# Four graph layers in one pipeline: gates as three float32r products, rows of q and k in two halves, another order of steps

## What was changed

`w_gru` is split once into a high float32r part and the rest, and moves from a tile of its own into the ring `pr`, which is free until the first exponentials. Per graph, the three inputs of the gates (`t_hT`, `nmp_T`, `xconv_T`) get a high part by ScalarE and a low part by GpSimd; `xconv_T` uses the tiles of the convolution's input for that. Each gate product becomes three. To make room, `v_lap` shares a tile with `gcn_pre`, `nmp_T` with `y_T`, and `msg` is written over `emb`. q and k are written to DRAM part by part, and loaded back for heads 0 to 3 and 4 to 7 apart, each half with semaphores of its own. Nearly all slots get other numbers.

More of the change, by code:

```diff
@@ L60 @@
[L60 to L66, removed]
-    conv2=(35, 37, 37, 38, 38, 38, 39, 41, 44, 46, 65, 66, 71, 72, 73, 83, 89),
+    max=(0, 1, 4, 11, 21, 29, 34, 38, 42, 43, 44, 46, 48, 50, 52, 57),
+    take=(0, 0, 1, 2, 4, 7, 11, 16, 25, 26, 37, 47, 47, 51, 52, 56),
+    scores=(47, 49, 51, 53, 55, 61, 71, 72, 74, 78, 81, 86, 91, 93, 96, 98),
+    exp=(58, 58, 63, 63, 64, 69, 70, 73, 74, 75, 80, 81, 82, 85, 86, 87),
@@ L68 @@
+    probs=(49, 51, 55, 60, 70, 71, 74, 75, 77, 85, 85, 93, 98, 99, 99, 99),
+    use=(69, 70, 71, 71, 78, 78, 82, 85, 95, 95, 97, 97, 97, 97, 99, 99),
+    qpart=(74, 78, 81),
+    kpart=(74, 80, 85),
+    qrest=(79, 87),
+    krest=(79, 92),
+    agg=(23, 26, 27, 30),
+    lap=(48, 50, 51, 54),
+    colsum=(39, 39, 40, 41),
+    conv2=(40, 40, 41, 41, 41, 41, 41, 41, 42, 43, 46, 61, 66, 70, 71, 72, 87),
     dist=(42, 44),
-    near=(44, 50),
-    mask=(63, 63, 64, 65),
-    nmp=(61, 61, 61, 63),
+    near=(53, 54),
@@ L155, in build @@
         w_emb = sb("w_emb", [P, D + NSE])
-        w_gru = sb("w_gru", [P, 3, 3 * D])
+        w_gruh = sb("w_gruh", [P, 3, 3 * D], F32R)
+        w_grul = sb("w_grul", [P, 3, 3 * D], F32R)
         w_conv2h = sb("w_conv2h", [P, TAPS, D], F32R)
@@ L192, in build @@
         u_scaled = sb("u_scaled", [P, NT, D])
-        v_lap = sb("v_lap", [P, NT, D])
+        v_lap = gcn_pre
         pre = sb("pre", [P, NT, D])
@@ L222, in build @@
         t_hT = sb("t_hT", [P, N])
+        t_high = sb("t_high", [P, N], F32R)
+        t_low = sb("t_low", [P, N], F32R)
         conv_h = sb("conv_h", [P, N + 2 * PAD], F32R)
@@ L225, in build @@
         emb = sb("emb", [P, NT, D + NSE])
-        msg = sb("msg", [P, NT, D])
         s_rest = sb("s_rest", [P, 2, NT, NSE])
@@ L237, in build @@
         near = sb("near", [P, NT, N])
-        nmp_T = sb("nmp_T", [P, N])
+        nmp_high = sb("nmp_high", [P, N], F32R)
+        nmp_low = sb("nmp_low", [P, N], F32R)
         y_T = sb("y_T", [P, N])
+        nmp_T = y_T
         xconv_T = sb("xconv_T", [P, N])
@@ L248, in build @@
         w_conv2 = pr[:, :, :, :].rearrange("p a b n -> p (a b n)")[:, 0:TAPS * D].rearrange("p (k n) -> p k n", n=D)
+        w_gru = pr[:, :, :, :].rearrange("p a b n -> p (a b n)")[:, TAPS * D:(TAPS + 9) * D].rearrange(
+            "p (k n) -> p k n", n=3 * D)
         q_dram = nc.dram_tensor("q_dram", [2, 3, P, N], BF16).ap()
@@ L315, in build @@
         s_ks = sem("k_split")
[L316 to L319, removed]
+        s_qd = [sem("q_written0"), sem("q_written1"), sem("q_written2")]
+        s_kd = [sem("k_written0"), sem("k_written1"), sem("k_written2")]
+        s_qst = [[sem(f"q_stacked{half}{group}") for group in range(2)] for half in range(2)]
+        s_kst = [[sem(f"k_stacked{half}{group}") for group in range(2)] for half in range(2)]
         s_mp = sem("max_scores")
@@ L344, in build @@
         s_thT = sem("t_hT_ready")
+        s_tsp = sem("t_hT_high")
+        s_tl = sem("t_hT_low")
         s_c1 = sem("conv1_product")
@@ L359, in build @@
         s_nmp = sem("nmp_ready")
+        s_nl = sem("nmp_low")
         s_cs = sem("conv_summed")
         s_xc = sem("xconv_ready")
+        s_xl = sem("xconv_low")
         s_gr = sem("gate_r_product")
@@ L446, in iteration @@
                 if front:
[L447 to L450, removed]
+                    for part in range(2):
+                        write_parts(front, part)
                     wait_alone(sp, s_ep, (front - 2).count(2 * EXPS, 2 * EXPS), s_passed_sp)
[L453 to L462, removed]
+                    load_rows(front, 0, 0)
[4 more added lines that the diff above has]
+                        load_rows(front, part, 1)
             pipeline(sp, iteration)
@@ L577, in fold_parameters @@
                 dve.tensor_tensor(w_conv2l[:, :, :], w_conv2, w_conv2h[:, :, :].bitcast(F32), ALU.subtract).then_inc(s_bn, 1)
+                dve.tensor_copy(w_gruh[:, :, :], w_gru).then_inc(s_bnv, 1)
+                dve.wait_ge(s_bnv, 8)
+                dve.tensor_tensor(w_grul[:, :, :], w_gru, w_gruh[:, :, :].bitcast(F32), ALU.subtract).then_inc(s_bn, 1)
             def norm_stats(src, stat, mom, s_stat, s_mom, value):
@@ L743, in iteration @@
                             dve.wait_ge(s_embp, tail.count(1, 1))
+                            wait(dve, s_np, tail.count(1))
                             dve.tensor_tensor(emb[:, :, :], p_e4[:, :, 0:D + NSE],
@@ L836, in iteration @@
                     if slot == 0 and is_first(att):
-                        act.wait_ge(s_bn, 3)
+                        act.wait_ge(s_bn, 4)
                         act.wait_ge(s_late_const, N_LATE_CONST)
@@ L905, in iteration @@
                             act.wait_ge(s_qp, front.count(3, j + 1))
-                            if j == 0:
-                                wait(act, s_qd, front.count(16))
+                            wait(act, s_qd[j], front.count(16))
                             act.activation(q_part[:, j, :], p_f[:, 1, :], ACT.Copy).then_inc(s_qs, 1)
@@ L910, in iteration @@
                             act.wait_ge(s_kp, front.count(3, j + 1))
-                            if j == 0:
-                                wait(act, s_kd, front.count(16))
+                            wait(act, s_kd[j], front.count(16))
                             act.activation(k_part[:, j, :], p_f[:, 0, :], ACT.Copy).then_inc(s_ks, 1)
@@ L924, in iteration @@
                             act.wait_ge(s_yTp, tail.count(1, 1))
+                            wait(act, s_nl, tail.count(1))
                             act.activation(y_T[:, :], p_exp[:, 0, :], ACT.Copy).then_inc(s_yT, 1)
@@ L940, in iteration @@
                             act.wait_ge(s_emb, tail.count(1, 1))
-                            wait(act, s_np, tail.count(1))
-                            act.activation(msg[:, :, :], emb[:, :, 0:D], ACT.Relu).then_inc(s_msg, 1)
+                            act.activation(emb[:, :, 0:D], emb[:, :, 0:D], ACT.Relu).then_inc(s_msg, 1)
                         if at == SLOT["copyE"]:
@@ L1024, in iteration @@
                     if slot == 0 and is_first(att):
-                        pe.wait_ge(s_bn, 3)
+                        pe.wait_ge(s_bn, 4)
                         pe.wait_ge(s_tail_weights, 16 * N_TAIL_WEIGHTS)
@@ L1030, in iteration @@
                         for k in due(slot, "max"):
+                            if k % 8 == 0:
+                                pe.wait_ge(s_qst[att.par][k // 8], att.loads() * SPLITS)
+                                pe.wait_ge(s_kst[att.par][k // 8], att.loads() * SPLITS)
                             if k == 0:
-                                pe.wait_ge(s_qst[att.par], att.loads() * SPLITS)
-                                pe.wait_ge(s_kst[att.par], att.loads() * SPLITS)
                                 wait(pe, s_mpart, (att - 1).count(10, 6))
@@ L1180, in iteration @@
                                 wait(pe, s_hn, tail.count(1))
-                            mm = pe.matmul(p_out[:, :], msg[:, t, :], near[:, t, :], start=(t == 0),
+                            mm = pe.matmul(p_out[:, :], emb[:, t, 0:D], near[:, t, :], start=(t == 0),
                                            stop=(t == NT - 1))
@@ L1186, in gate @@
                         def gate(dst, cols, rows_in):
-                            for n, (k, rhs) in enumerate(rows_in):
-                                last = pe.matmul(dst, w_gru[:, k, cols * D:cols * D + D], rhs[:, :], start=(n == 0),
-                                                 stop=(n == len(rows_in) - 1))
+                            terms = [(w, k, part) for k, high, low in rows_in
[3 more added lines that the diff above has]
+                                                 stop=(n == len(terms) - 1))
                             return last
                         def gate_inputs():
-                            pe.wait_ge(s_nmp, tail.count(1, 1))
-                            pe.wait_ge(s_xc, tail.count(1, 1))
-                        x_parts = [(1, nmp_T), (0, xconv_T)]
+                            pe.wait_ge(s_tl, tail.count(1, 1))
+                            pe.wait_ge(s_nl, tail.count(1, 1))
+                            pe.wait_ge(s_xl, tail.count(1, 1))
+                        t_parts = [(2, t_high[:, :], t_low[:, :])]
+                        x_parts = [(1, nmp_high[:, :], nmp_low[:, :]),
+                                   (0, conv_h[:, PAD:PAD + N], conv_l[:, PAD:PAD + N])]
                         if at == SLOT["grur"]:
@@ L1200, in iteration @@
                                 pe.wait_ge(s_oT, newest_tail.count(2, 2))
-                            gate(p_out[:, :], 0, [(2, t_hT)] + x_parts).then_inc(s_gr, 1)
+                            gate(p_out[:, :], 0, t_parts + x_parts).then_inc(s_gr, 1)
                         if at == SLOT["gruz"]:
                             gate_inputs()
-                            gate(p_conv[:, :], 1, [(2, t_hT)] + x_parts).then_inc(s_gz, 1)
```

(3 more changed lines are left out.)

## The computation

```
q, k, v = split_heads(h @ Wq.T), split_heads(h @ Wk.T), split_heads(h @ Wv.T)
scores = einsum('bhqd,bhkd->bhqk', q, k) / sqrt(16) + log(adj + 1e-6)
out = softmax(scores) @ v
...
x_conv = relu(bn(conv17(relu(bn(conv1(h))))) + h)
x_nmp = einsum('bnm,bmd->bnd', exp(-dist) * adj, relu(h @ w_msg.T + b_msg))
gi = concat([x_conv, x_nmp]) @ w_ih.T + b_ih
gh = h @ w_hh.T + b_hh
r = sigmoid(gi_r + gh_r); z = sigmoid(gi_z + gh_z)
n = tanh(gi_n + r * gh_n)
x = x + (1 - z) * n + z * h
```

## Baseline

| what | before |
| --- | --- |
| time, median of 3 runs | 1373.19 us (1368.91 to 1373.54) |
| the profiled execution's own time | 1374.17 us |
| its span | 1372.4 us |
| TensorE busy (matmul) | 1181.4 us, 86% |
| VectorE busy | 1012.6 us, 74% |
| ScalarE busy | 805.1 us, 59% |
| GpSimd busy | 301.8 us, 22% |
| chain that ended last, by engine | PE 47%, DVE 35%, ACT 8%, issue 5% |

### One profiled run, no edit

One profiled execution on the slowest core, in us unless ns is written; L12 is line 12 of the kernel. 1 busy time (PEld: TensorE's weight loads), 2 busy tenths in 40 slices (PEclk: granted clock), 3 DMA queues, 4 the chain that ended last, 5 costly groups with the idle time before them and its releaser, 6 DMA issues.

```text
span 1372.4 us, 17822 instructions
## 1 busy us (share of the span) xinstructions
PE 1181.4 (86%) x5840; PEld 656.6 (48%) x5840; DVE 1012.6 (74%) x2441; ACT 805.1 (59%) x1553; POOL 301.8 (22%) x342
## 2 busy tenths in 40 slices
PE   2446899898989999898989999898989999898876
PEld 2223364555545464545545453645545453644343
DVE  1337587988979696988879696988879696976741
ACT  2225558484756657584856667584857667572522
POOL 4202031311404031311304031312303031300101
PEclk9667799999999999999999999999999999998989
DMA  4050604224060605123050606033060606041100
GB/s 119 1 107 1 139 1 73 75 43 97 10 138 9 139 9 95 52 52 88 22 127 9 139 9 121 26 57 83 31 117 9 138 9 131 9 64 37 39 8 8
DMA packets 82477, 83.76 MB, mean 61 GB/s; under 512 B 8144, under 2 KB 66000, under 8 KB 82384
## 3 DMA queue, kind: packets, MB, share of 16 engines
q1 hardware_dynamic: 82384, 82.61, 28.3%
HBM read 65.42 MB, written 16.78 MB: 60 GB/s over the span
## 4 chain that ended last, share of the span: by engine, by line
PE 47%; DVE 35%; ACT 8%; issue 5%; DMA 2%; POOL 2%; SPq 1%; POOLq 0%; DVEq 0%; ACTq 0%
DVE maxes L599 13%; PE p_out L1018 7%; PE p_exp L1005 6%; PE p_max L997 4%; PE p_conv L1188 3%; PE p_out L1188 3%; ACT pr L832 3%; PE p_f L1094 3%; PE p_out L1181 3%; DVE f_stat L582 2%; PE p_f L1086 2%; DVE pr L623 2%; PE p_conv L1156 2%; PE p_conv L1157 2%; PE p_conv L1158 2%
## 5 line engine op out<-in xcount | busy, mean ns | idle before, releaser
L599 DVE TENSOR_REDUCE maxes<-p_max 128x1 f32<-128x512 f32 x512 | 326.0, 680 | 127.1 <-PE p_max L997 126.4
L623 DVE SCALAR_TENSOR_TENSOR pr<-adj_T,pr 128x1024 f32<-128x1024 f32 x256 | 302.6, 1218 | 20.3 <-ACT pr L832 20.2
L832 ACT ACTIVATE pr<-p_exp 128x512 f32<-128x512 f32 x512 | 277.6, 596 | 60.7 <-PE p_exp L1005 57.5
L997 PE MATMUL p_max<-k_st,q_st 96*128 96x512 bf16 x512 | 175.0, 398 | 51.6 <-DVE maxes L599 30.6
L1005 PE MATMUL p_exp<-q_st,k_st 99*128 99x512 bf16 x512 | 167.8, 386 | 17.6 <-ACT pr L832 14.8
L1018 PE MATMUL p_out<-pr,vals 128*32 128x512 f32 x1024 | 137.6, 613 | 3.0 <-ACT o_T L848 3.0
L1156 PE MATMUL p_conv<-conv_h,w_conv2h 128*128 128x512 f32 x272 | 131.9, 485 | 3.4 <-DVE conv_l L740 3.4
L997 PEld LDWEIGHTS p_max<-k_st,q_st 96*128 96x128 bf16 x512 | 49.0, 99 | 139.3 <-DVE maxes L599 93.9
L506 POOL TENSOR_SCALAR t_var<-t_mom 128x4 f32<-128x4 f32 x16 | 3.7, 230 | 491.3 <-DVE t_mom L586 491.3
L1005 PEld LDWEIGHTS p_exp<-q_st,k_st 99*128 99x128 bf16 x512 | 45.9, 98 | 134.2 <-ACT pr L832 101.6
L1157 PE MATMUL p_conv<-conv_h,w_conv2l 128*128 128x512 f32 x272 | 108.4, 399 | 0.0
(11 more groups left out here) (178 smaller groups left out, 2000.2 us busy)
## 6 DMA issues: line engine op xcount, KB each, us to landing
adj_T<-adj_t SPq DMA_DIRECT2D x16, 1024.0 KB, 8.0
mask_T<-adj_t SPq DMA_DIRECT2D x16, 1024.0 KB, 10.5
q_st<-q_dram SPq DMA_DIRECT2D x96, 128.0 KB, 4.8
k_st<-k_dram SPq DMA_DIRECT2D x96, 128.0 KB, 8.0
q_dram<-q_part SPq DMA_DIRECT2D x16, 384.0 KB, 2.6
k_dram<-k_part SPq DMA_DIRECT2D x16, 384.0 KB, 3.1
x_in<-x SPq DMA_DIRECT2D x16, 256.0 KB, 9.2
out<-x SPq DMA_DIRECT2D x16, 256.0 KB, 2.4
```

The source lines that it names most:

```text
L599: dve.tensor_reduce(maxes[:, h, 2 * half + b:2 * half + b + 1], p_max[:, b, :], AX.X, ALU.max).then_inc(s_mx, 1)
L623: dve.scalar_tensor_tensor(out=pr[:, r, :, :], in0=adj_T[:, att.par, t, :].unsqueeze(1).to_broadcast([P, 2, N]), scalar=ADJ_EPS, in1=pr[:, ...
L832: act.activation(pr[:, k % RING, b, :], p_exp[:, b, :], ACT.Exp).then_inc(s_e, 1)
L997: pe.matmul(p_max[:, b, :], q_st[0:SCORE_ROWS, att.par, h, qb * P:qb * P + P], k_st[0:SCORE_ROWS, att.par, h, :], start=True, stop=True).t ...
```

## Measured

New time over old: 0.950, so faster.

The changed kernel takes 1304.06 us (median of 4, 1300.48 to 1308.36), the kernel before 1373.32 us in the same comparison: ratio 0.950, 95% interval 0.947 to 0.954.

What follows compares the result with a forecast made beforehand. TensorE was taken to bound the kernel; 1373 - 21 (gates) - 5 (loads) - 5 (idle time) + 2 (drain) = 1344 us, with a range of 1315 to 1366 us.

Steps and rivals of the forecast that it cites:

- TensorE bounds: Steady stretch: of 76.6 us per graph TensorE is busy 71.0, leaving 5.6 us spread over many short waits.
- Gates, 21 us forecast: Nine gate products per graph on TensorE go from 7.7 to 6.4 us: 1.3 us less, 21 us over 16 graphs.
- The late chain before the gate: Last tap, VectorE's sum, two relus, GpSimd's subtraction, then the gate; expected to be covered by TensorE's other products.
- Loads by four heads matter once, while the pipeline fills: Loads of q and k: half of a 128 KB load, begun once a part is written, gives some 5 us once.
- 5 us from idle time: New order of the steps, not costed step by step: 5 us taken from idle time.
- A longer drain, 2 us: End of the execution, while the pipeline drains: 2 us more from the longer chain.
- The way to slower that was named (1403 us): Late chain before the gate not covered: 3.2 us open per graph against 1.3 saved, 30 us more; slower given 0.07.

## Looking back

### Why the prediction was right in direction and short in size

The main cause of the measured 69 us is that the new order and the halved loads of q and k work together, graph after graph, in the steady stretch. With both, and the gates left as float32, the kernel takes 1316.1 us, 57 us less than before. The loads alone take 1365.0 us (7 us less), the order alone 1485.7 us (113 us more). With halved loads the new order starts the scores of a graph 9.3 us after the last remainder of k (the product that makes the third of its three parts), where the old one left 16.0. Whole loads need the longer time: with them, the new order leaves TensorE waiting 8.3 to 10.6 us ahead of the first score of every graph but the first, and the changed kernel with whole loads takes 1481.1 us. In the old order they were just in time (from the third graph on a wait of 1.2 us at most, 0.3 on average), so that halving them freed nothing there.

- **TensorE bounds, with some 5.6 us of pauses a graph: right.** After the change it is still the busiest engine, 68.3 us of a period of 72.1 with 4 us of pauses, but VectorE is closer, with 63.4 us for 62.9.
- **Gates, 21 us forecast: right in mechanism, mis-sized.** On TensorE the forecast 1.3 us a graph is there: nine matmuls in 2.2 us for three products that took 2.6. In the kernel they are worth 12 us (1316.1 to 1304.1), 0.7 us a graph. The forecast priced the subtractions on GpSimd alone and put their effect on VectorE at nothing. In most graphs one of VectorE's 16 largest steps takes 2.2 us instead of 1.2 beside one subtraction, and another 1.43 beside a second, 1.0 us a graph on average; that this is what takes the rest back was not tested by itself. The Trainium skill ("SBUF — State Buffer", Who interferes with whom) states that a VectorE instruction with two SBUF inputs contends with a GpSimd instruction that reads SBUF; these numbers (1.2 us alone, 2.2 beside a subtraction) agree.
- **The late chain before the gate is covered: right.** In the whole execution of the changed kernel the gates wait once, 3.6 us, for GpSimd's late subtraction. In the old order, with places of my choice for the new steps, the same gate waited 2.5 us or more in every graph, and the kernel took 1431.6 us.
- **"Loads by four heads matter once, while the pipeline fills": the step that failed.** It priced the loads by the kernel before, whose order let the first score come just when whole loads had landed, so that hardly a wait for them showed. For that order it holds: the halved loads alone gave 7 us. But the forecast was for the new order, and there whole loads cost 177 us, 11 us a graph (1481.1 against 1304.1).
- **The new order, "5 us from idle time": mis-sized for the same cause.** Loads and order were put at 10 us together and give 57. The period fell from 76.6 to 72.9 us with the same products; TensorE's pauses account for 1.9 us of it and its busy time for 1.8, spread over many products. The pauses that went are mostly waits on ScalarE: with float32 gates, new order and halved loads, TensorE waits 0.9 us in the whole execution for `y_T` (17.3 in the kernel before), 3.2 for `pr` (14.8) and 4.9 for `t_hT` (11.2), but 20.6 for `y` (4.9). With the halved loads alone the first three stay, at 24.1, 15.0 and 11.8 us. Which of the moved steps gives how much was not taken apart.
- **A longer drain, 2 us: wrong.** From the last q product to the end it is 149.2 us, 7.1 us less than before.
- **The way to slower that was named (1403 us)** did not come about in the change; it was the old order that showed it.

### What to carry to other kernels

A wait that the profile does not show may be one that the order was built around: before a shorter latency is priced at nothing, look at how long the consumer has been held off, here 16.0 us from the last remainder of k to the first score, which the new order with halved loads cut to 9.3. Two changes can each be worth little or harm when made alone and carry the result together, so they are priced as a pair: what does the earlier arrival let the order do? And a load whose first half is enough to begin with is given a semaphore for that half; waiting for both cost 114 us here.

### What the runs showed of the hardware that was not expected

**A wait costs more than its length.** With whole loads in the new order, TensorE had a pause of 9.58 us, and the windows behind it show a lower granted clock:

```profile
661.00:673.60 12.60, 3.11 (x17) 1.52 (x16) 1.94 (x2) 3.41 (x8) 0.00 (x0) 0.77 1.18 135
673.60:680.00 6.40, 6.31 (x26) 4.75 (x26) 2.19 (x4) 1.28 (x2) 0.00 (x0) 0.65 0.84 321
680.00:690.00 10.00, 9.28 (x65) 7.74 (x62) 9.55 (x25) 5.04 (x12) 0.23 (x1) 1.00 0.00 0
```

Matmuls of 512 columns start 0.43 us apart there (675.78 and 676.21) and 0.23 apart at a granted clock of 1.00: the lower of the two levels, 1.2 GHz for 2.4. TensorE's unnamed waits ahead of the first scores add up to 141.3 us in that kernel, and it is 177 us slower than the changed one; over the whole execution its granted clock is 0.903 for 0.956. The Trainium skill ("TensorE: Matmul & The Clock Gate", What's actually happening) describes the gate that releases the full clock only to a busy engine; this trace agrees.

**One small instruction of VectorE was held for 4.3 us, and the period with it.** Two periods of the changed kernel took 76.6 and 78.0 us instead of 72.1. In each of them an instruction of VectorE that multiplies 8 elements a partition, and took 0.16 us in the second graph, with GpSimd idle, takes 4.3 us while GpSimd masks four tiles in a row. VectorE and GpSimd in the first of the two (timeline):

```profile
402.33 4.28 DVE L715 TENSOR_TENSOR deg_rs<-deg_pow,deg_nz 128x8 f32<-128x8 f32 x1
```

```profile
401.63 4.96 POOL L582 TENSOR_TENSOR near<-near,mask_T 128x512 f32<-128x512 f32 x4
```

VectorE's instruction ends at 406.61 us, GpSimd's fourth at 406.59: it did not get in between the four. But the same four masks run beside it in every graph from the third on, and in the twelve others it takes 0.6 to 0.8 us and ends as the first of the four does. So the same neighbours can hold it for one instruction or for all; what decides was not found. With float32 gates it is held for 3.05 us in five graphs, and just the five periods in which that happens last 74.4 to 74.6 us, the other ten at most 73.7.

**Halved loads keep the DMA queues busy for less time.** The same 82.6 MB took 28.3% of the 16 engines' span before, 18.9% with the halved loads alone and 20.0% after the change, and x_in landed after 2.9 us instead of 9.2. Why was not looked into.
